# Reordered queues between the output projection and the first FFN group of a decoder layer

### Which function is being tuned?

```python
x = x + attn(layernorm(x))        # one head of 256: q, k, v = split(x @ Wqkv + bqkv)
                                  # softmax(q @ k.T / 16) @ v @ Wo + bo
x = x + fake_quant(layernorm(x), s1, z1) @ fake_quant(ctx, s2, z2)   # round to 0..255, per batch
x = x + ffn(layernorm(x))
# ffn, 3584 hidden rows in blocks of 64:
inter = xf @ c1_w.T @ c2_w.T      # rank 16
idx   = argmax of inter in each block of 64
h     = relu(w1[idx] . xf)        # only the chosen row of each block
out   = h @ w2t[idx]
```

### What does the change do?

It only moves work: no instruction is added or dropped, but for one chain of `roots` and `norm_scale` more. In `JOBS` and in TensorE's queue, batch 1's two O jobs go from behind WO tile 3 to behind WO tile 1; T3, XA and CB are interleaved otherwise; `score_pair(0, 0)` and `(0, 1)` stand behind the first `plain_hidden` and no longer inside products. In `CHAINS`, norm 2's batch 0 is scaled in two chains of two tiles, so norm 2 has four. `c2` is loaded when the second column sums are done (before: when the last tile is centred), and VectorE cuts it behind `round_q1(7)` and not behind `lo_u(0)`. The queues of ScalarE, VectorE and GpSimd follow in a like order.

```diff
--- before.py
+++ after.py
@@ -45,12 +45,16 @@
     jobs += [("Q", 1, c) for c in range(4)] + both("V", 1)
     jobs += [("PT", 0, i) for i in range(4)] + [("S", 1, i) for i in range(4)] + both("O", 0)
     jobs += [("PT", 1, i) for i in range(4)]
-    for t in range(4):
+    jobs += both("WO", 0) + both("WO", 1) + both("O", 1)
+    for t in range(2, 6):
         jobs += both("WO", t)
-    jobs += both("CB", 0) + both("O", 1) + both("WO", 4) + both("WO", 5) + both("XA", 0) + both("WO", 6) + both("WO", 7)
-    jobs += both("XA", 1) + both("CB", 1) + both("XA", 2) + both("XA", 3) + both("XA", 4) + both("XA", 5)
-    jobs += both("T3", 0) + both("T3", 1) + both("XA", 6) + both("T3", 2) + both("T3", 3) + both("XA", 7)
-    jobs += both("T3", 4) + both("T3", 5)
+    jobs += both("CB", 0) + both("WO", 6) + both("XA", 0) + both("WO", 7) + both("XA", 1) + both("CB", 1)
+    for t in range(2, 6):
+        jobs += both("XA", t)
+    jobs += both("T3", 0) + both("XA", 6)
+    for t in range(1, 5):
+        jobs += both("T3", t)
+    jobs += both("XA", 7) + both("T3", 5)
     jobs += [("U", 0)] + both("T3", 6) + both("T3", 7)
     return jobs
 
@@ -69,7 +73,7 @@
 UNIT_BANKS = [5, 3, 4, 1, 2, 0, 5, 3, 4, 1, 2, 0, 5, 3, 4, 1]
 SUMS = ("u2", "u4", "c11", "u7", "v22", "c12", "c22", "c21")
 
-CHAINS = [(0, 0, 1), (0, 1, 1), (0, 2, 2), (0, 4, 4), (1, 0, 4), (1, 4, 2), (1, 6, 2), (2, 0, 4), (2, 4, 2), (2, 6, 2)]
+CHAINS = [(0, 0, 1), (0, 1, 1), (0, 2, 2), (0, 4, 4), (1, 0, 2), (1, 2, 2), (1, 4, 2), (1, 6, 2), (2, 0, 4), (2, 4, 2), (2, 6, 2)]
 W_ORDER = (2, 0, 1)
 HI_KINDS = ("T1", "Q", "V", "PT", "O", "T3")
 
@@ -444,7 +448,7 @@
                 load_w2(0, j)
             sp.wait_ge(mm_done, nth("WO", 7, 1) + 1)
             sp.dma_start(c1_raw[:, :, :], c1).then_inc(c1_loaded, 16)
-            sp.wait_ge(q1_done, NT)
+            sp.wait_ge(mm_done, nth("CB", 1, 1) + 1)
             load_c2(0)
             sp.wait_ge(c2_done, 1)
             load_c2(1)
@@ -595,21 +599,17 @@
                 nc.gpsimd.tensor_tensor(T_lo[n][:, k, :], T_raw[n][:, k, :], T_hi[n][:, k, :].bitcast(F32),
                                         ALU.subtract).then_inc(T_lo_done, 1)
 
-            add_corr(0)
-            add_corr(1)
-            add_corr(2)
             plain_lo(0, 0)
-            for t in range(3, NT):
+            for t in range(NT):
                 add_corr(t)
             nc.gpsimd.iota(order[:, :], pattern=[[-1, BLK]], base=BLK, channel_multiplier=0,
                            allow_small_or_imprecise_dtypes=True).then_inc(order_ready, 1)
-            for t in range(4):
+            for t in range(5):
                 norm3(t)
-            plain_lo(0, 1)
-            for t in range(4, NT):
+            for i in range(1, 4):
+                plain_lo(0, i)
+            for t in range(5, NT):
                 norm3(t)
-            plain_lo(0, 2)
-            plain_lo(0, 3)
             lo_w2(0, 0)
             lo_w2(0, 1)
             pool.wait_ge(bank_free, NJ)
@@ -894,59 +894,62 @@
             act.wait_ge(root_table, 1)
             nc.scalar.activation(eps_root, eps, ACT.Sqrt)
 
-            for t in range(TB):
-                variance(1, t)
+            variance(1, 0)
+            variance(1, 1)
+            hi_O(1, 0)
             roots(1, 0)
-            hi_O(1, 0)
+            hi_O(1, 1)
             norm(1, 0)
-            hi_O(1, 1)
             norm(1, 1)
             centre_q1(0)
+            variance(1, 2)
             centre_q1(1)
+            variance(1, 3)
+            roots(1, 2)
+            plain_hi(0, 0)
+            copy_q1T(0)
             norm(1, 2)
-            copy_q1T(0)
             norm(1, 3)
-            plain_hi(0, 0)
             centre_q1(2)
             centre_q1(3)
             copy_q1T(1)
             roots(1, 4)
-            copy_q1T(2)
             variance(2, 0)
             norm(1, 4)
             norm(1, 5)
+            copy_q1T(2)
+            copy_q1T(3)
             centre_q1(4)
-            copy_q1T(3)
+            variance(2, 1)
             centre_q1(5)
-            variance(2, 1)
+            roots(1, 6)
             copy_q1T(4)
-            roots(1, 6)
             variance(2, 2)
             norm(1, 6)
-            copy_q1T(5)
             norm(1, 7)
             variance(2, 3)
             roots(2, 0)
+            copy_q1T(5)
             variance(2, 4)
             centre_q1(6)
             centre_q1(7)
             copy_q1T(6)
-            both(hi_T, 2, 0)
-            both(hi_T, 2, 1)
             variance(2, 5)
             roots(2, 4)
+            both(hi_T, 2, 0)
             plain_hi(0, 1)
+            plain_hi(0, 2)
+            both(hi_T, 2, 1)
+            both(hi_T, 2, 2)
             copy_q1T(7)
-            both(hi_T, 2, 2)
+            plain_hi(0, 3)
             both(hi_T, 2, 3)
+            both(hi_T, 2, 4)
             variance(2, 6)
-            both(hi_T, 2, 4)
             both(hi_T, 2, 5)
             variance(2, 7)
             roots(2, 6)
             hi_u(0)
-            plain_hi(0, 2)
-            plain_hi(0, 3)
             both(hi_T, 2, 6)
             both(hi_T, 2, 7)
             hi_w2(0, 0)
@@ -1322,57 +1325,58 @@
             lo_O(0, 1)
             for i in range(TB):
                 lo_PT(1, i)
-            for t in range(TB):
-                add_WO(t)
-            copy_CB(0)
+            add_WO(0)
+            add_WO(1)
+            lo_O(1, 0)
             norm_scale(1, 0)
-            lo_O(1, 0)
+            lo_O(1, 1)
             round_q1(0)
-            lo_O(1, 1)
+            add_WO(2)
             round_q1(1)
+            add_WO(3)
             add_WO(4)
             stats_of(4, "WO")
+            norm_scale(1, 2)
+            add_WO(5)
+            copy_CB(0)
             round_q1(2)
             round_q1(3)
-            add_WO(5)
             stats_of(5, "WO")
+            add_WO(6)
             add_XA(0)
             norm_scale(1, 4)
-            add_WO(6)
+            add_WO(7)
             stats_of(6, "WO")
-            add_WO(7)
+            add_XA(1)
             round_q1(4)
+            copy_CB(1)
             round_q1(5)
-            add_XA(1)
-            copy_CB(1)
             stats_of(7, "WO")
             add_XA(2)
             norm_scale(1, 6)
+            add_XA(3)
             dve.wait_ge(c1_loaded, 16)
             wide = c1_raw[:, :, :].rearrange("p k (o r) -> p k o r", o=1)
             link(nc.vector.tensor_copy(c1_cut[:, :, :, :], wide.to_broadcast([P, KD, SLOTS, RANK])))
             odd = c1_cut[:, :, :, :].rearrange("p k (a s) r -> p k a s r", s=2)[:, :, :, 1, :]
             nc.vector.tensor_tensor(odd, wide.to_broadcast([P, KD, SLOTS // 2, RANK]), odd.bitcast(F32),
                                     ALU.subtract).then_inc(c1_done, 1)
-            add_XA(3)
             add_XA(4)
             norm_scale(2, 0)
             round_q1(6)
             round_q1(7)
+            cut_c2(0)
             add_XA(5)
+            norm_scale(2, 4)
+            lo_T(2, 0)
+            add_XA(6)
             row_biases()
-            lo_T(2, 0)
-            lo_T(2, 1)
-            add_XA(6)
-            norm_scale(2, 4)
-            lo_T(2, 2)
-            lo_T(2, 3)
+            for t in range(1, 5):
+                lo_T(2, t)
             add_XA(7)
-            lo_T(2, 4)
             lo_T(2, 5)
             norm_scale(2, 6)
             lo_u(0)
-            cut_c2(0)
             dve.wait_ge(order_ready, 1)
             pick_first(0, 0)
             lo_T(2, 6)
@@ -1777,38 +1781,38 @@
             mix_values(0, 1)
             for i in range(TB):
                 transpose_probs(1, i)
-            for t in range(TB):
+            project_out(0)
+            project_out(1)
+            mix_values(1, 0)
+            mix_values(1, 1)
+            for t in range(2, 6):
                 project_out(t)
             column_sums(0)
-            mix_values(1, 0)
-            mix_values(1, 1)
-            project_out(4)
             pe.wait_ge(id_b_ready, 1)
             transpose_q1(0)
-            project_out(5)
+            project_out(6)
+            quantised_product(0)
             transpose_q1(1)
-            quantised_product(0)
-            project_out(6)
-            transpose_q1(2)
             project_out(7)
             quantised_product(1)
+            transpose_q1(2)
+            column_sums(1)
             transpose_q1(3)
-            column_sums(1)
             quantised_product(2)
             transpose_q1(4)
             quantised_product(3)
+            quantised_product(4)
             transpose_q1(5)
-            quantised_product(4)
             quantised_product(5)
             transpose_q1(6)
             transpose_norm(2, 0)
+            quantised_product(6)
             transpose_norm(2, 1)
-            quantised_product(6)
+            transpose_norm(2, 2)
             transpose_q1(7)
-            transpose_norm(2, 2)
             transpose_norm(2, 3)
+            transpose_norm(2, 4)
             quantised_product(7)
```

(7 more changed lines are left out.)

### What does the profiler show before the change?

One profiled execution on the slowest core, in us unless ns is written; L12 is line 12 of the kernel. 1 busy time (PEld: TensorE's weight loads), 2 busy tenths in 40 slices (PEclk: granted clock), 3 DMA queues, 4 the chain that ended last, 5 costly groups with the idle time before them and its releaser, 6 DMA issues.

```text
span 801.5 us, 11470 instructions
## 1 busy us (share of the span) xinstructions
PE 787.8 (98%) x3888; PEld 641.0 (80%) x3888; DVE 595.5 (74%) x958; ACT 248.4 (31%) x372; POOL 432.3 (54%) x264
## 2 busy tenths in 40 slices
PE   8999998998999999999999999999999999999998
PEld 8888885567887888888888888888888888888886
DVE  6645668876884878777777878788878777777864
ACT  6456657872132131212212130303121212212030
POOL 3936798445999974443525353545454443525340
PEclk9999999999999999999999999999999999999999
DMA  9126403000110111111111111111111111111104
GB/s 343 58 105 210 158 1 106 4 8 7 59 46 9 59 53 60 53 59 52 59 52 59 52 57 36 41 37 52 59 52 59 52 59 52 59 52 52 52 13 197
DMA packets 22616, 53.22 MB, mean 66 GB/s; under 512 B 4545, under 2 KB 6593, under 8 KB 22465
## 3 DMA queue, kind: packets, MB, share of 16 engines
q1 hardware_dynamic: 22448, 51.86, 18.6%
q10 hardware_dynamic: 144, 1.05, 0.4%
HBM read 48.70 MB, written 4.19 MB: 66 GB/s over the span
## 4 chain that ended last, share of the span: by engine, by line
PE 91%; DVE 3%; POOL 2%; DMA 2%; ACT 1%; issue 1%; SPq 0%; DVEq 0%; POOLq 0%; ACTq 0%
PE bank L1742 13%; PE bank L1743 13%; PE bank L1744 13%; PE bank L1647 11%; PE bank L1649 11%; PE bank L1648 11%; PE bank L1460 3%; PE bank L1462 3%; PE bank L1461 3%; PE bank L1601 3%; PE bank L1638 2%; PE bank L1656 2%; PE bank L1476 1%; DMA x<-x_in 1%; DMA xn<-ctx_in 1%
## 5 line engine op out<-in xcount | busy, mean ns | idle before, releaser
L1742 PE MATMUL bank<-w_hi,h_hi 128*128 128x512 f32 x448 | 176.2, 393 | 0.0
L1743 PE MATMUL bank<-w_lo,h_hi 128*128 128x512 f32 x448 | 175.0, 391 | 0.0
L1744 PE MATMUL bank<-w_hi,h_lo 128*128 128x512 f32 x448 | 174.4, 389 | 0.0
L1248 DVE TENSOR_TENSOR x<-bank,x 128x512 f32<-128x512 f32 x208 | 133.5, 685 | 50.0 <-PE bank L1744 50.0
L553 POOL TENSOR_TENSOR lo_r<-r,slot 128x512 fp32r<-128x512 f32 x52 | 67.5, 1299 | 159.8 <-ACT slot L778 159.7
L1744 PEld LDWEIGHTS bank<-w_hi,h_lo 128*128 128x128 f32 x448 | 84.1, 188 | 18.0
L1742 PEld LDWEIGHTS bank<-w_hi,h_hi 128*128 128x128 f32 x448 | 84.1, 188 | 15.7
L1743 PEld LDWEIGHTS bank<-w_lo,h_hi 128*128 128x128 f32 x448 | 84.4, 188 | 15.2
L1647 PE MATMUL bank<-xT_hi,slot 128*128 128x512 f32 x240 | 95.5, 398 | 0.0
L1648 PE MATMUL bank<-xT_lo,slot 128*128 128x512 f32 x240 | 94.2, 393 | 0.0
L1649 PE MATMUL bank<-xT_hi,lo_r 128*128 128x512 f32 x192 | 75.5, 393 | 0.0
(11 more groups left out here) (203 smaller groups left out, 1601.8 us busy)
## 6 DMA issues: line engine op xcount, KB each, us to landing
r<-w SPq DMA_DIRECT2D x56, 256.0 KB, 3.5
w_raw<-w SPq DMA_DIRECT2D x28, 512.0 KB, 4.0
x<-x_in SPq DMA_DIRECT2D x8, 512.0 KB, 10.3
ctx_raw<-ctx_in SPq DMA_DIRECT2D x8, 512.0 KB, 4.1
xn<-ctx_in SPq DMA_DIRECT2D x8, 512.0 KB, 4.9
out<-x SPq DMA_DIRECT2D x7, 512.0 KB, 2.7
W_raw<-wqkv SPq DMA_DIRECT2D x6, 512.0 KB, 10.5
c_raw<-c SPq DMA_DIRECT2D x112, 16.0 KB, 2.0
```

The costliest lines, as they stand in the source:

```text
L1248: nc.vector.tensor_tensor(x[:, t, c], bank[unit_banks(g)[p]][:, :], x[:, t, c], ALU.add).then_inc(unit_added, 1)
L1742: nc.tensor.matmul(dst, h_hi[:, j, m], w2_hi[:, j, c], start=j == 0, stop=False)
L1743: nc.tensor.matmul(dst, h_hi[:, j, m], w2_lo[:, j, c], start=False, stop=False)
L1744: last = nc.tensor.matmul(dst, h_lo[:, j, m], w2_hi[:, j, c], start=False, stop=j == GJ - 1)
```

### How fast was the old version?

| | before |
|---|---|
| time, median of 3 | 803.59 us (803.38 to 805.4) |
| profiled execution, its time | 803.34 us |
| its span | 801.5 us |
| granted TensorE clock, mean | 0.998 |
| PE (TensorE matmul) busy | 787.8 us, 98% |
| PEld (weight load) busy | 641.0 us, 80% |
| DVE (VectorE) busy | 595.5 us, 74% |
| ACT (ScalarE) busy | 248.4 us, 31% |
| POOL (GpSimd) busy | 432.3 us, 54% |
| PE's share of the chain that ended last | 91% |

### What happened to the run time?

The kernel needs nearly the same time, 0.39% less.

The changed kernel takes 800.7 us (median of 5, 800.03 to 802.29) against 803.59 us: a ratio of 0.9961, 95% interval 0.9946 to 0.9976, so 3.1 us or 0.39% faster by the ratio, and 2.9 us by the two medians. The forecast was 798.6 us.

What follows compares the result with a forecast made beforehand. TensorE was taken to bound the kernel. Removing 3.2 + 1.2 + 2.2 + 1.7 = 8.3 us and adding 3.3 us of new holes nets 5.0 us: 803.6 - 5.0 = 798.6 us, range 795.8 to 801.6.

Steps and rivals of the forecast that it cites:

- First wait: TensorE's 3.2 us wait in Wo's fifth tile for the low part of batch 1's attention output; claimed to go.
- Third wait: TensorE's 2.2 us wait at the first score product, for VectorE's cut of c2; claimed to go with c2 cut earlier.
- The clock: Granted clock of 0.69, then 0.97, after the first score product: 1.7 us lost, most likely to go.
- Second wait: TensorE's 1.2 us wait at the seventh transpose for a centred tile of quantised norm 2; claimed mostly to go.
- The rival: Slower kernel, chance 0.05: VectorE and ScalarE fall behind, 6.6 us of waits return at products 5 to 7, 808.6 us.
- New holes: Transpose-copy waits: tile 3 0.8, product 5 1.2, product 6 0.3, norm 3 tiles before product 7 1 us; 3.3 together.

### Why was the prediction right on the direction and 2 us too low?

The forecast was 798.6 us, 5.0 us saved; the kernel took 800.7 us, 0.9 us inside the upper end of the range, and 3.1 us saved by the comparison. The main cause of the gain is that the first score product no longer waits for the cut of c2 (2.23 us), with the drop of the clock behind it (1.7 us): with the c2 move alone in the old kernel it takes 800.97 us, against 804.01 us of the old kernel on the same chip. The rest of the change takes about as much as it gives: 3.25 us at the fifth tile of the output projection (Wo), against 3.0 us of new holes and 0.8 us more at the seventh transpose of quantised norm 2, where TensorE waits until VectorE has rounded and ScalarE centred the tile. The forecast had that last term as 1.2 us saved; it came out as 0.8 us lost, and these 2.0 us are nearly all of the 2.1 us between forecast and result.

- **First wait, 3.2 us at Wo's fifth tile, goes: right.** It went whole. The reason given, that two Wo tiles now cover the split, was only part of it: with the O jobs put back alone, but split by VectorE one after the other, 1.4 us came back and the time was 802.05 us. The remaining 1.9 us were VectorE's order, a rounding of 2.39 us between the two splits, beside GpSimd; a rounding takes 0.68 us with GpSimd at rest, so about 1.7 us of the old wait (an estimate from the two durations) were a collision that the prediction did not see.
- **Third wait, 2.2 us at the first score product, goes, and it was c2 although the profile names GpSimd: right.** With c2 alone moved in the old kernel the wait is gone. The cause given was one of two that suffice: with c2 put back late in the changed kernel the time stays at 800.33 us, since the product itself now comes later. And GpSimd had a share after all: the cut of c2 took 2.71 us beside its subtractions and 0.78 us with GpSimd all but at rest, so about 1.9 of the 2.23 us (an estimate from these durations) were the collision.
- **The clock, 1.7 us: right in the profile, too sure over the executions.** The granted clock of that stretch went from 0.69 to 1.00. But a wait elsewhere can bring the drop back. With c2 late, the profile shows 0.78 and 0.88 from 160 to 170 us, behind the 1.9 us at the seventh transpose; the changed kernel's own profile has 1.00 there behind the same wait. Nor is a drop always paid in full: from that transpose to the first rank projection the run with the drop took 14.79 us, the changed kernel 14.88, as the slower matmuls filled holes.
- **Second wait, 1.2 us at the seventh transpose, mostly goes: wrong, and this is the step that failed.** It grew to 1.91 us. The prediction priced VectorE's work by its durations of before. The new order put the cut of c1 beside two of GpSimd's SBUF additions, where the cut had lain in a gap of 1.13 us between them, and it took 4.55 us and not 1.55. With the cut moved to a stretch where GpSimd rests it took 1.37 us, the wait vanished, and the kernel took 798.51 us, against the forecast of 798.6. That it is so close is in part luck, as the executions of that kernel spread over 1.4 us.
- **The rival, "VectorE and ScalarE fall behind the denser TensorE": right in kind, far too large.** It gave 808.6 us with all waits back and the clock lost twice. They did fall behind at one place only, by 0.8 us more than before, and by collision, not by fullness: the run with the cut elsewhere has the same work on both engines.
- **New holes, 0.8 + 1.2 + 0.3 + 1.0 = 3.3 us: right in size**, 0.69 + 1.12 + 0.52 + 0.71 = 3.04 us. The first was 1.44 us in three of six profiles of the changed kernel and its variants, so 3.04 is one of two outcomes. Adding them up was also looser than it looked. With transpose 5 moved early the hole ahead of product 5 shrank by 0.76 us, the seventh transpose waited 0.99 us longer, and the time was 800.22 us. A hole between TensorE's last result that the side engines need and TensorE's wait for them is free; one ahead of that result is not: with the O jobs put back, 1.4 us at Wo's fifth tile took nothing off the seventh transpose's wait (2.2 us).

The Trainium skill's page "SBUF — State Buffer", section "Who interferes with whom", says that VectorE and GpSimd share one pair of SBUF ports, that a VectorE copy, cast or `tensor_scalar` in a two-port mode contends with GpSimd, that a VectorE operation with two SBUF inputs contends with a GpSimd operation that reads SBUF, and that of a two-port operation and a GpSimd operation the one issued first keeps the shared ports for its whole instruction while the other is blocked. The runs agree. The cast took 0.68 us with GpSimd at rest and 1.83 beside it, the subtraction with two SBUF operands 0.69 and 2.72, one rounding 0.68 and 2.39; the sum with a PSUM operand took 1.28 us either way. The ends fit a block until GpSimd is through: the subtraction of c1 ended 0.55 us after GpSimd's additions (158.25 and 157.70 us), and with GpSimd held back the two roundings ended 1.18 us after them (161.67 and 160.49), each time a little under the 0.69 and 1.29 us that they take alone. No run was made to test this by itself.

### What carries over to other kernels?

When queues are reordered, a duration from the old profile holds only next to the same neighbours: look for SBUF-only work of VectorE on a deadline chain, and see what GpSimd does at the same time in the new order. And look the same way at the waits to be removed: by the estimates above, more than half of each of the two large ones was such a collision. Attribute a gain by making the smallest part of the change alone, since here one move was worth as much as the whole. Before counting a new hole, ask which engine times the next wait behind it, and whether the hole lies behind the last result that this engine needs.

### What was not expected of the hardware?

- The same cut of c1 took 1.37 us with GpSimd at rest and 4.55 us beside its additions, 3.3 times as long. Holding GpSimd back by one wait moved half of the loss to the next VectorE instructions with operands in SBUF alone: two roundings took 2.89 us and not 1.29.
- Two roundings with GpSimd's addition starting 0.2 us behind them took 1.29 us in three profiles and 3.44 in three others, with the queues up to there the same (but for the O jobs in one), and moved TensorE by 0.75 us. What decides was not tried.
- A wait of 1.9 us on TensorE was followed by a drop of the granted clock in one kernel's profile (0.78 and 0.88 over 10 us) and by none in another's (1.00). A longer wait, 3.25 us in the kernel before, was followed by none either (1.00 from 120 to 140 us), and that of 2.23 us by 0.69. With c2 alone moved, executions of one and the same kernel at a mean clock of 1.0 took 799.13 to 799.67 us, and those at 0.996 to 0.998 took 800.97 to 801.77 us. What decides between the two was not tried.
